# Head of the second attention: weights split inside the last feed-forward steps, key and query factors on two engines, another order of the first products

**Profiler page.** How to read it: one execution, slowest core, us unless ns; L and a number is a source line. 1 busy time by engine, 2 the same in 40 slices (tenths; PEclk the granted TensorE clock), 3 DMA queues, 4 the chain that set the end, 5 groups by cost and what they waited for, 6 DMA issues and landing times. The chain is left out here.

```text
span 2301.5 us, 38161 instructions
## 1 busy us (share of the span) xinstructions
PE 2143.8 (93%) x12318; PEld 1866.9 (81%) x12318; DVE 1553.5 (68%) x3786; ACT 1248.7 (54%) x3339; POOL 559.2 (24%) x1274
## 2 busy tenths in 40 slices
PE   5999999999998899997999999999999998589993
PEld 4899999999997678886788888888888887368882
DVE  6777777777777884433566666666666667767776
ACT  4554545455444533333666666666666666257772
POOL 1000000001001122223333334333333432134451
PEclk8999999999999999998999999999999999789997
DMA  6112112112111220002111111111112111268886
GB/s 251 65 51 79 61 53 77 46 68 77 46 64 47 69 74 1 1 4 70 46 56 47 56 56 63 46 55 46 55 46 74 54 38 38 82 219 294 291 276 265
DMA packets 74386, 195.82 MB, mean 85 GB/s; under 512 B 8448, under 2 KB 39192, under 8 KB 61488
## 3 DMA queue, kind: packets, MB, share of 16 engines
q1 hardware_dynamic: 64432, 173.60, 21.6%
q0 software_dynamic: 7680, 16.80, 2.2%
q10 hardware_dynamic: 2176, 4.19, 0.5%
HBM read 177.78 MB, written 25.17 MB: 88 GB/s over the span
## 5 line engine op out<-in xcount | busy, mean ns | idle before, releaser
L579 PE MATMUL bank<-l_wkv_hi,l_ctxT 128*128 128x256 f32 (+1 forms) x1024 | 278.4, 344 | 9.9 <-DMA l_ctxT<-ctx_split 5.3
L982 DVE TENSOR_TENSOR l_v_lo<-bank,l_v_hi 128x128 fp32r<-128x128 f32 (+1 forms) x256 | 91.6, 358 | 215.8 <-ACT l_v_hi L810 214.4
L982 DVE TENSOR_TENSOR l_pT_lo<-bank,l_pT_hi 128x512 fp32r<-128x512 f32 x256 | 175.0, 684 | 81.4 <-ACT l_pT_hi L835 81.4
L829 ACT ACTIVATE l_probs<-l_scored,l_nbias 128x256 f32<-128x256 f32 x256 | 128.2, 502 | 168.2 <-DVE l_nbias L1035 165.3
L579 PE MATMUL bank<-xnT_hi,l_wq_hi 128*128 128x512 f32 x512 | 210.6, 411 | 0.0
L579 PE MATMUL bank<-l_wo_hi,l_oT_hi 128*128 128x512 f32 x512 | 208.7, 408 | 1.1 <-DVE l_oT_lo L982 1.1
L579 PEld LDWEIGHTS bank<-l_wkv_hi,l_ctxT 128*128 128x128 f32 x1024 | 183.0, 193 | 31.4 <-issue 9.0
L579 PE MATMUL bank<-xnT_lo,l_wq_hi 128*128 128x512 f32 x512 | 202.7, 396 | 0.0
L579 PE MATMUL bank<-xnT_hi,l_wq_lo 128*128 128x512 f32 x512 | 202.3, 395 | 0.0
L579 PE MATMUL bank<-l_wo_hi,l_oT_lo 128*128 128x512 f32 x512 | 200.4, 391 | 0.0
L579 PE MATMUL bank<-l_wo_lo,l_oT_hi 128*128 128x512 f32 x512 | 200.2, 391 | 0.0
(11 more groups left out here) (281 smaller groups left out, 5936.5 us busy)
## 6 DMA issues: line engine op xcount, KB each, us to landing
l_ctxT<-ctx_split SPq DMA_DIRECT2D x64, 1024.0 KB, 4.8
moe_raw_gu<-in_L_ffn_gate_up_proj SPq DMA_DIRECT2D x32, 1024.0 KB, 6.4
moe_raw_dn<-in_L_ffn_down_proj SPq DMA_DIRECT2D x32, 512.0 KB, 5.4
l_raw_a<-in_L_xattn_Wq SPq DMA_DIRECT2D x16, 512.0 KB, 5.8
l_raw_a<-in_L_xattn_Wo SPq DMA_DIRECT2D x16, 512.0 KB, 5.5
x_sb<-in_x SPq DMA_DIRECT2D x4, 1024.0 KB, 11.1
ctx_split<-ct SPq DMA_DIRECT2D x4, 1024.0 KB, 13.6
moe_raw_gu<-moe_y_rows SPq DMA_DIRECT2D x4, 1024.0 KB, 11.6
```

Of the source, the lines that this page charges most:

```text
L579: mm = nc.tensor.matmul(out, a[x], b[y], start=(i == 0), stop=(i == n - 1))
L829: ins = nc.scalar.activation(probs[u % 2][:, t, :], src, ACT.Exp, bias=nbias[:, i:i + 1], scale=scale, accum_out=rsum[:, i:i + 1])
L982: nc.vector.tensor_tensor(pair[1], src, pair[0].bitcast(F32), ALU.subtract).then_inc(done, 1)
```

**Old kernel.**

| what | value |
| --- | --- |
| time, median of 3 (lowest, highest) | 2306.06 us (2305.16, 2306.27) |
| the profiled execution: its time, its span | 2303.56 us, 2301.5 us |
| mean granted TensorE clock | 0.969 |
| busy share of the span: TensorE, its weight loads | 93%, 81% |
| busy share: VectorE, ScalarE, GpSimd | 68%, 54%, 24% |
| last feed-forward product, first product of the second attention | start at 1061.83 us, at 1065.35 us |

**Task.**

```python
def rmsnorm(x, g, eps=1e-5):
    var = jnp.mean(jnp.square(x), axis=-1, keepdims=True)
    return x * jax.lax.rsqrt(var + eps) * g
...
q = (hidden_states @ Wq).reshape(B, Sq, H, D)           # 16 heads of 128
k = (encoder_hidden_states @ Wk).reshape(B, Skv, H, D)
v = (encoder_hidden_states @ Wv).reshape(B, Skv, H, D)
q = rmsnorm(q, gq)
k = rmsnorm(k, gk)
scores = jnp.einsum('bqhd,bkhd->bhqk', q, k) * scale
attn = jax.nn.softmax(scores, axis=-1)
out = jnp.einsum('bhqk,bkhd->bqhd', attn, v).reshape(B, Sq, H * D)
return out @ Wo
...
x = x + _L0_xattn_ref(_layernorm(x), ...)
x = x + _L0_ffn_ref(_layernorm(x), ...)
x = x + _L1_xattn_ref(_layernorm(x), ctx_1024, ...)
x = x + _L1_ffn_ref(_layernorm(x), ...)
```

**Modification.** Three things are moved. (1) The splits of the second attention's first weights leave the end of the feed-forward's block: ScalarE makes the high parts of the key/value weights and of head 0's query weights behind feed-forward step 45 (of 0 to 47), and head 1's behind its last copy of turned rows; GpSimd makes the low parts behind steps 45 and 46. (2) The first norm factors are parted: GpSimd makes those of the keys as soon as the keys' sums are there, VectorE those of head 0's queries. (3) In the prologue TensorE makes the query product of head 1 ahead of head 0's sums of squares, and VectorE takes another order: the arrears of rows 2 and 3 one split later, the early tiles' statistics between the splits, and the low part of head 1's queries behind the split of the keys.

```diff
--- before.py
+++ after.py
@@ -287,18 +287,31 @@
         load_wkv(sp, 0)
         load_wq(sp, 0)
 
+    def scalar_kv(act):
+        weights_hi(act, a.wkv_flat, a.raw_b_flat, (a.wkv_in, 32))
+
+    def scalar_q(act, h):
+        weights_hi(act, a.wq_of[h], a.raw_wq_of[h], (a.wq_in, 16))
+
+    def gpsimd_kv(pool):
+        weights_lo(pool, a.wkv_flat, a.raw_b_flat, 1, a.wkv_split)
+
+    def gpsimd_q(pool, h):
+        weights_lo(pool, a.wq_of[h], a.raw_wq_of[h], h + 2, a.wq_split)
+
     def scalar(act):
-        weights_hi(act, a.wkv_flat, a.raw_b_flat, (a.wkv_in, 32))
+        scalar_kv(act)
         for h in range(HB):
-            weights_hi(act, a.wq_of[h], a.raw_wq_of[h], (a.wq_in, 16))
+            scalar_q(act, h)
 
     def gpsimd(pool):
-        weights_lo(pool, a.wkv_flat, a.raw_b_flat, 1, a.wkv_split)
+        gpsimd_kv(pool)
         for h in range(HB):
-            weights_lo(pool, a.wq_of[h], a.raw_wq_of[h], h + 2, a.wq_split)
+            gpsimd_q(pool, h)
 
     a.load_wq, a.load_wkv, a.load_ctx, a.weights_hi, a.weights_lo = load_wq, load_wkv, load_ctx, weights_hi, weights_lo
     a.sync, a.scalar, a.gpsimd = sync, scalar, gpsimd
+    a.scalar_kv, a.scalar_q, a.gpsimd_kv, a.gpsimd_q = scalar_kv, scalar_q, gpsimd_kv, gpsimd_q
     return a
 
 
@@ -347,7 +360,6 @@
             gain = sb("gain", [P, 1])
             ones = sb("ones", [P, 1])
         else:
-            den_chain = sem("den_chain")
             mask_u8 = sb("mask_u8", [P, T], U8)
             mask_bias = sb("mask_bias", [P, T], BF16)
             scored = [sb(f"scored{i}", [P, 2, S]) for i in range(2)]
@@ -366,6 +378,7 @@
         q_split, kv_split, kT_split, pT_split, o_split, bias_done, rden_done, y_added, p_normed, dve_chain = (
             sem(n) for n in ("q_split", "kv_split", "kT_split", "pT_split", "o_split", "bias_done", "rden_done", "y_added",
                              "p_normed", "dve_chain"))
+        den_chain = sem("den_chain")
         if rms:
             k_sq, k_chain, q_chain, k_ready, qsum_out, q_ready = (
                 sem(n) for n in ("k_sq", "k_chain", "q_chain", "k_ready", "qsum_out", "q_ready"))
@@ -492,11 +505,13 @@
                 if over(hg, g + 1):
                     return
                 pool.wait_ge(kv_hi, count(TG, 2 * TG, hg, g))
-                pool.wait_ge(qsum_out, count(HB, HB + 1, hg, g))
-                if not first:
+                if first:
+                    factors(slice(0, nk), k_chain, hg, g)
+                else:
+                    pool.wait_ge(qsum_out, count(HB, HB + 1, hg, g))
                     pool.wait_ge(exp_done, count(UN, 2, hg, g))
-                factors(slice(0, nk + TG), k_chain, hg, g)
-                pool.sem_inc(q_ready, 1)
+                    factors(slice(0, nk + TG), k_chain, hg, g)
+                    pool.sem_inc(q_ready, 1)
                 kn3 = kn[:, :, :].rearrange("p t (h d) -> p (t h) d", d=HD)
                 scale = rr[:, 0:nk].rearrange("p (a b) -> p a b", b=1).broadcast_to([P, nk, HD])
                 gp.tensor_tensor(kn3, kn3, scale, ALU.mult).then_inc(k_ready, 1)
@@ -701,9 +716,9 @@
             if not rms:
                 project_q(*PROLOGUE, 1)
             else:
+                project_q(*PROLOGUE, 1)
                 pe.wait_ge(const_in, 33)
                 sum_q(0, 0, 0)
-                project_q(*PROLOGUE, 1)
             turn_k(*PROLOGUE)
             pe.sem_inc(pv_made, 2)
             pe.sem_inc(y_made, TG)
@@ -1081,6 +1096,21 @@
                 for t in range(TG * group, TG * (group + 1)):
                     nc.vector.bn_aggr(k.ln_mv[:, t, :], k.ln_stats[:, t, :]).then_inc(ln_aggr, 1)
 
+            def first_query_factors():
+
+                cols = slice(nk, nk + TG)
+                done = [0]
+
+                def step(ins):
+                    ins.then_inc(den_chain, 1)
+                    done[0] += 1
+                    dve.wait_ge(den_chain, done[0])
+
+                dve.wait_ge(qsum_out, 1)
+                step(nc.vector.tensor_scalar(var[:, cols], sums[:, cols], 1.0 / HD, EPS, ALU.mult, ALU.add))
+                rsqrt_steps(nc.vector, rr[:, cols], tmp[:, cols], var[:, cols], step)
+                dve.sem_inc(q_ready, 1)
+
             def first_statistics(tiles):
                 for t in tiles:
                     nc.vector.bn_stats(k.ln_stats[:, t, :], k.x_sb[:, t, :]).then_inc(ln_stats, 1)
@@ -1106,27 +1136,31 @@
                 first_statistics(first_tiles[TG:])
             for t in range(TG):
                 if arrears is not None:
-                    for i in ((0, 1), (2, ), (3, ), ())[t]:
+                    for i in ((0, 1), (), (2, ), (3, ))[t]:
                         arrears(dve, i, probs[i % 2][:, :, :].rearrange("p t s -> p (t s)"))
                 split_kv(*PROLOGUE, t)
                 if AHEAD and t == 0:
                     first_moments()
-            split_q(*PROLOGUE, 0)
-            if rms:
-                take_sums(0, 0, 0)
-            split_q(*PROLOGUE, 1)
             if rms:
                 dve.wait_ge(const_in, 33)
                 nc.vector.scalar_tensor_tensor(gain[:, :], gain_in[:, 0:1], SM_SCALE, gain_in[:, 1:2], ALU.mult, ALU.mult).then_inc(dve_chain, 1)
-                first_statistics(first_tiles)
+                first_statistics(first_tiles[:3])
+                split_q(*PROLOGUE, 0)
+                first_statistics(first_tiles[3:])
                 first_moments()
+                take_sums(0, 0, 0)
+                first_query_factors()
             else:
+                split_q(*PROLOGUE, 0)
+                split_q(*PROLOGUE, 1)
                 dve.wait_ge(const_in, 16)
                 nc.vector.tensor_scalar(mask_bias[:, :], mask_u8[:, :], -MASKED, MASKED, ALU.mult, ALU.add).then_inc(dve_chain, 1)
                 dve.wait_ge(dve_chain, 1)
             dve.sem_inc(o_split, 1)
             for h in range(nkv):
                 split_k(*PROLOGUE, h)
+            if rms:
+                split_q(*PROLOGUE, 1)
             if AHEAD:
                 turned_low(0, 1)
             biases(0, 0, 0)
@@ -1383,8 +1417,12 @@
                 pool.wait_ge(fz_hi, n + 1)
                 nc.gpsimd.tensor_tensor(fz[n % 2][1][:, :], fuse[n % 2][:, :], fz[n % 2][0][:, :].bitcast(F32),
                                         ALU.subtract).then_inc(fz_split, 1)
-            pool.wait_ge(cleared, 1)
-            following.gpsimd(pool)
+                if n == NF * NG - 3:
+                    pool.wait_ge(cleared, 1)
+                    following.gpsimd_kv(pool)
+                if n == NF * NG - 2:
+                    for h in range(HB):
+                        following.gpsimd_q(pool, h)
 
         @block.vector
         def _(dve):
@@ -1524,6 +1562,10 @@
                 nc.scalar.copy(fz[n % 2][0][:, :], fuse[n % 2][:, :]).then_inc(fz_hi, 1)
                 if (i, f) in normalised:
                     normalise(normalised[i, f])
+                if (i, f) == (NG - 1, NF - 3):
+                    act.wait_ge(cleared, 1)
+                    following.scalar_kv(act)
+                    following.scalar_q(act, 0)
 
             scale_up(0)
             scale_up(1)
@@ -1533,8 +1575,8 @@
                     step(a, b)
                     continue
                 turned_high(r, a, b)
-            act.wait_ge(cleared, 1)
-            following.scalar(act)
+                if (a, b) == (len(jobs) - 1, 1):
+                    following.scalar_q(act, 1)
 
         @block.tensor
         def _(pe):
```

**Outcome.** New time over old: 0.9956, so close to no change.

The changed kernel takes 2295.05 us in the median (2293.98 to 2296.25) against 2305.5 us (2304.07 to 2306.27) for the kernel before; the ratio is 0.9956, with a 95% interval of 0.9945 to 0.9968, or 10 us less (7 to 13 us). The profiled execution took 2295.04 us with a span of 2293.3 us, 8.2 us less than the span before.

What follows compares the result with a forecast made beforehand. TensorE bounds the kernel, but in the touched stretch it waits for small chains on other engines. First scores 8.1 to 9.6 us earlier, nothing given back: 2306.1 - 9.3 = 2296.8 us, range 2293.8 to 2299.6.

Steps and rivals of the forecast that it cites:

- The boundary: Between feed-forward and first key product: splits moved into idle feed-forward steps let the block end with TensorE, 2.6 us off.
- The key/value part: VectorE's key/value splits: one addition made later gives about 0.4 us; last value copy ends at about 1071.0, not 1073.94.
- The keys' factors: Prologue on GpSimd: parted, they start at about 1071.2 instead of 1079.41; scaled keys ready at 1077.7 instead of 1085.9.
- The way from there to the scores: Turning, copy, query factors, keys' low parts: first scores between 1080.8 and 1082.3 instead of 1090.41, 8.1 to 9.6 us earlier.
- The 9.3 us: Whole kernel: the amount taken off 2306.1 us for the earlier first scores, giving 2296.8 us.
- the product of head 1: TensorE in the prologue: without the gap before it, it leaves the half-clock stretch and is over before the keys' turning.
- Carrying on to the end: From first scores through the TensorE-bound loop: nothing gives the 8.1 to 9.6 us back.
- the named way to the other side: Waits of 2 and 3 us before the scores leave some 20 us half clock, costing 10 us: 2307 us; slower had 0.02.

**Why the prediction was right.**

**The measured outcome and its main cause.** The kernel became 10 us faster (ratio 0.9956, interval 0.9945 to 0.9968; the traces show 8.2 us) because the first scores of the second attention start 8.4 us earlier after the feed-forward. 3.5 us of that come with the early splits of the weights, as the run with that part alone shows: the wait at the boundary fell from 3.13 us to 0.47 us, and most of the rest came with head 0's sums, which ran at half clock for all of their 1.83 us before and in 1.24 us then. The other 4.9 us come from the parted factors and the new orders of TensorE and VectorE together, and from no two of the three in full. From the first scores to the last instruction the profiled executions of all eight kernels take between 1209.4 and 1211.7 us, so the gain over the kernel before is made ahead of them. On top of the early weights, the factors parted in the old orders brought 0.7 us, the orders with joined factors 0.7 us, the factors parted with TensorE's new order alone 1.4 us, with VectorE's alone 2.1 us, and all three 4.9 us. These are differences between single traces.

**The boundary.** The prediction took 2.6 us off, the time between the feed-forward's last product and GpSimd's end of the weights. The time from the one stage's last product to the other's first went from 3.52 to 0.86 us, 2.66 us less. The splits cost the feed-forward nothing that the trace shows: GpSimd and ScalarE still idled before their feed-forward rows, and from GpSimd's row of step 45 to the last product it is 14.82 us before (1047.01 to 1061.83) and 14.84 us after (1047.43 to 1062.27). One reading under this step was too generous. It gave both engines 4 us and more of idle time in these steps. That holds for GpSimd (4.15 and 5.07 us at a stretch), but ScalarE's longest idle stretch there is 2.28 us:

```profile
1049.20 0.69 ACT L1520 ACTIVATE ffn_silu<-bank,ffn_scales 128x512 f32<-128x512 f32 x1 [2.28 <-PE bank L1574]
```

ScalarE's splits fitted all the same (1.56 us behind step 45, 0.63 us behind its last copy of turned rows).

**The key/value part.** 0.4 us were expected from one addition moved back. Counted from the feed-forward's last product, the last value copy ended at +12.11 us before and at +9.07 us after, 3.04 us less; without the boundary's 2.66 us that is 0.4 us. Right.

**The keys' factors.** The prediction had them start at 1071.2 and the scaled keys ready at 1077.7. They started at 1071.54 and were ready at 1077.94, in a trace whose feed-forward ended 0.4 us later than before. Right.

**The way from there to the scores.** This is the step whose parts were off, though its sum held. The forecast was 3 us for VectorE's query factors, or 4.6 us at GpSimd's pace, and 1.5 us for turning and copy. Turning and copies took 2.43 us (1078.00 to 1080.43); the 1.5 us were too short even by the kernel before, where they took 2.01 us (1085.94 to 1087.95):

```profile
1085.94 1.09 PE L623 MATMUL bank<-ident,l_kn 128*128 128x128 f32 x8 [1.67 <-POOL l_kn L502]
...
1086.69 1.26 ACT L817 ACTIVATE l_kT_hi<-bank,l_gain 128x512 fp32r<-128x512 f32 x2 [1.30 <-PE bank L623]
```

The factors took from 1076.33 to 1080.64, 4.3 us, because the first of the 14 operations took 1.64 us where others take 0.17: it waited for GpSimd's scaling of the keys to end. With that scaling cut to a quarter the operation took 0.36 us, all 14 together 3.0 us, and the scores started 1.27 us earlier. So the 3 us were right for the operations themselves, and that the 4.6 us covered what came is luck: they stood for a slower pace of each operation, and it was one standstill that filled them. The turning took 1.71 us instead of the 1.09 us of before, nearly all of it at a half clock that followed TensorE's wait of 1.90 us; but as VectorE was the later of the two, the keys' low parts began at 1080.88 on the end of the factors (1080.64) and not on ScalarE's copy. The forecast gave 1080.8 to 1082.3 for the first scores; 1082.44 came, or 1082.0 with the feed-forward's end put where it is in the trace before, near its late end. The 9.3 us that were taken off the time lie near the other end of the 8.1 to 9.6 us and were given no reason; the first scores came 8.4 us earlier. So it is not to the sum's credit that the 9.3 us lie close to the 10 us of the medians.

**What the arithmetic left unsaid.** The sum went along one chain, the keys', and gave the parted factors the largest term: their start at 1071.2 instead of 1079.41 is 8.2 us earlier, of which 3 us are the boundary and the moved addition and 5.2 us the parting. As a head start for the keys that is right: in the old orders the scaled keys were ready 4.9 us earlier with parted than with joined factors (+15.92 and +20.81). But the chain holds only if nothing else stands in front of its links, and in the old orders three things did. With the factors parted and both orders old, the scaled keys were ready at 1079.54, but TensorE turned them at 1081.63, behind head 1's query product; VectorE took head 1's low part and 2.9 us of statistics ahead of the keys' low parts; ScalarE waited 0.83 us for a gain that VectorE made in between, which cost nothing there, as VectorE was later still. First scores came only 0.74 us earlier than with the early weights alone. The prediction saw the product of head 1 (it wrote that it would be over by then), but not VectorE's queue. That its total held is owed to the change, which had all three parts in it, and not to the sum, which never asked what the orders were worth.

**Carrying on to the end.** Nothing gives the gain back: from the first scores to the last instruction the trace before has 1211.1 us and the trace after 1210.9 us. In between the half clock moves. From the first scores to the loop's first key product it was 7.22 us before (1090.41 to 1097.63) and 8.25 us after (1082.44 to 1090.69), since the clock came back after 6.1 us of work instead of 3.9; a second half-clock stretch in the loop's first round, which covered 1116 to 1120 before, is shorter after: from the loop's first key product to the same product one round on it was 31.68 us before (1097.63 to 1129.31) and 30.43 us after (1090.69 to 1121.12), so 1.3 us come back. No run shows why it is shorter. Busy time and granted clock (PEclk) of that place in the loop's first round, in the kernel before:

```profile
core 0: us, PE busy (x) PEld busy (x) DVE busy (x) ACT busy (x) POOL busy (x), PEclk, DMA share, GB/s
1112.00:1116.00 4.00, 1.63 (x10) 1.24 (x10) 3.86 (x8) 3.00 (x9) 1.94 (x2) 0.84 0.00 0
1116.00:1120.00 4.00, 4.00 (x20) 3.90 (x19) 2.55 (x5) 1.91 (x4) 0.00 (x0) 0.50 0.00 0
1120.00:1124.00 4.00, 4.00 (x19) 3.31 (x18) 1.07 (x2) 0.97 (x3) 0.00 (x0) 0.80 0.00 0
```

The same place in the changed kernel:

```profile
core 0: us, PE busy (x) PEld busy (x) DVE busy (x) ACT busy (x) POOL busy (x), PEclk, DMA share, GB/s
1104.00:1108.00 4.00, 1.69 (x12) 1.07 (x11) 3.85 (x6) 3.01 (x8) 2.64 (x5) 1.00 0.00 0
1108.00:1112.00 4.00, 3.46 (x19) 3.49 (x19) 3.06 (x7) 2.48 (x6) 0.00 (x0) 0.63 0.00 0
1112.00:1116.00 4.00, 4.00 (x23) 3.50 (x22) 1.50 (x2) 1.66 (x4) 0.00 (x0) 0.94 0.00 0
```

The clock was the named way to the other side, with some 20 us of half clock that cost 10 us. The waits ahead of the scores came as that case had them (1.90 and 2.73 us), but the clock stayed half for 10.2 us in all (1078.3 to 1088.5), of which TensorE worked 7.5, and over both places together the net cost against the kernel before was about nothing.

**What is left open.** The medians show 10 us, the two traces 8.2 us. The interval of the ratio (7 to 13 us) holds both; executions of one kernel differ by 2 to 6 us, and no run here puts the difference at any place. What VectorE's new order is worth was measured as a whole; which of its moves (the additions, the statistics, the gain, head 1's low part) counts was not tried one by one. Nor was one new order alone with the factors joined.

**What to carry to other kernels.**

Where a stage starts with short chains that cross four in-order engines, write down for each engine what stands in its queue ahead of the chain's next link: freeing one link is worth little (0.7 us here) until the last queue has been reordered (4.9 us for all). Work for the next stage that needs only loaded data, such as splitting weights, belongs into the idle time of the last steps before the boundary, as the boundary waits for the slowest engine of all. When two chains are to run side by side on VectorE and GpSimd, look at which operations meet: here a small one on VectorE stood still until the large one on GpSimd had ended, which put off the first scores by 1.3 us.

**What the runs showed of the hardware.**

**VectorE stands still behind GpSimd.** A `tensor_scalar` of 128x4 in SBUF took 1.64, 1.80, 1.51, 1.03 and 0.36 us in five kernels, each time ending 0.02 to 0.03 us after GpSimd's running `tensor_tensor`, where others of its kind took 0.17 us once that one was over. The Trainium skill, page "SBUF — State Buffer", section "Who interferes with whom", states that GpSimd uses VectorE's second pair of ports, that `tensor_scalar` can take both pairs, and that whoever issues first holds the pair for the whole instruction while the other fully blocks. The traces agree, with the ends above. They also show that VectorE's subtraction with one operand in PSUM and one in SBUF went on unhindered beside GpSimd: head 0's low part took 0.67 us (at 1074.04) among small operations, against 0.69 us before. With the early weights alone head 1's low part took 0.69 us (at 1082.93) in the middle of the scaling of the keys, and the small `scalar_tensor_tensor` behind it, whose inputs lie in SBUF, took 0.87 us instead of 0.15 and ended with the scaling:

```profile
1082.50 1.90 POOL L506 TENSOR_TENSOR l_kn<-l_kn,l_rr 128x1024 f32<-128x1024 f32 x1 [0.18 <-POOL l_rr L59]
...
1083.54 0.87 DVE L1124 SCALAR_TENSOR_TENSOR l_gain<-l_gain_in 128x1 f32<-128x1 f32 x1
```

**The clock after short waits.** In the changed kernel TensorE waited 1.90 us, until 1078.00, after 9.3 us of unbroken work at 1.00 (from 1066.80); from 0.3 us into the turning on it was granted 0.50 (1.2 GHz) until 1088.5, with TensorE busy from 1082.44 on. In the run with TensorE's order put back, 2.30 us of waiting had sums behind it that took 1.84 us; in the changed kernel, with the head 1 product ahead of them and no wait, they took 0.95 us:

```profile
1075.14 0.95 PE L627 MATMUL bank<-l_ones,l_q 128*128 128x1 f32 x8
```

So a reordering that closes a 2 us wait was worth 0.9 us on the sums alone. A wait of this length is not always followed by half clock: in the kernel before, the turning came behind a wait of 1.67 us, was granted 1.00 and took 1.09 us.
